# TensorE's unrolled program becomes a loop over four groups, run twice, with a new end

### What does this kernel compute?

```python
q = target_item @ W_q.T
k = history_sequence @ W_k.T
v = history_sequence @ W_v.T
q = q.reshape(B, NUM_HEADS, HEAD_DIM)
k = k.reshape(B, -1, NUM_HEADS, HEAD_DIM).transpose(0, 2, 1, 3)
v = v.reshape(B, -1, NUM_HEADS, HEAD_DIM).transpose(0, 2, 1, 3)
scores = jnp.einsum('bhd,bhld->bhl', q, k) / SCALE
m = (mask != 0)[:, None, :]
scores = jnp.where(m, scores, -jnp.inf)
attn = jax.nn.softmax(scores, axis=-1)
out = jnp.einsum('bhl,bhld->bhd', attn, v)
out = out.reshape(B, NUM_HEADS * HEAD_DIM)
return out @ W_o.T
```

### Which lines change?

TensorE's program for groups 0 to 6 becomes a loop of two turns over a body of four groups (`pe.Fori(0, 2)`), in which three blocks are run in one turn only, under a register `turn`. So that both turns read the same addresses and wait on the same constants, there is one `keys` and one `masked` tensor: ScalarE places the keys of group g+4 in place after the scores of group g, VectorE copies the second mask over the first ahead of group 4, and TensorE lowers seven semaphores at the end of the first turn. The weights of the last group's third unit have no buffer of their own any more. The first projection (groups 0 to 3) moves behind the loop, and groups 4 to 7 are projected together as the last matmuls. In the loop the scores of group 6 are no longer split around group 5's weighted sum; at the end the scores of B1 and C1 come earlier in TensorE's order, and VectorE's and ScalarE's orders are changed to go with it. The diff, cut:

```diff
+LOOPED = 4
...
 
-    PROJECTED = [(0, 4), (4, LAST), (LAST, GROUPS)]
...
         xT = [sb(f"xT{k}", [P, ROW]) for k in range(2)]
-        keys = [sb(f"keys{c}", [P, NB, CG * TILES, A, H, PAIR]) for c in range(CHUNKS)]
+        keys = sb("keys", [P, NB, CG * TILES, A, H, PAIR])
+        uT1 = sb("uT1", [P, NB * CG * TILES * H * PAIR])
         probs = [sb(f"probs{k}", [P, T, QUAD]) for k in range(2)]
         probsT = [sb(f"probsT{k}", [P, T, A, HB]) for k in range(2)]
...
         mask_in = sb("mask_in", [P, CHUNKS, L], I32)
-        masked = [sb(f"masked{c}", [P, T, PAIR, J], BF16) for c in range(CHUNKS)]
...
-            nc.gpsimd.memset(weights_end[:], 0.0).then_inc(weights_zeroed, 1)
-            make_masked(nc.gpsimd, 1).then_inc(masked_ready[1], 1)
-            pool.wait_ge(weights_zeroed, 3)
-
-            pool.wait_ge(masked_ready[1], 1)
+            make_masked(nc.gpsimd, masked_later, 1).then_inc(masked_later_ready, 1)
+            pool.wait_ge(weights_zeroed, 2)
+
+            pool.wait_ge(masked_later_ready, 1)
             for u in range(NU):
                 pool.wait_ge(probsT_ready, u + 1)
-                if 2 <= u < C1:
+                if 2 <= u <= A1:
 
                     pool.wait_ge(ctx_ready, u - 1)
-                copy_weights(nc.gpsimd.tensor_copy, u, pool_copies(u)).then_inc(weights_by_pool, 1)
+                copy_weights(nc.gpsimd.tensor_copy, u, pool_copies(u)).then_inc(
+                    weights_by_pool if u < WHOLE - 1 else late_by_pool, 1)
 
 
         @block.vector
...
-                nc.vector.transpose(probsT[u % 2][:, t0:t1].rearrange("p t a m -> p (t a m)"),
-                                    probs[u % 2][:, t0:t1].rearrange("p t j -> p (t j)")).then_inc(probsT_ready, 1)
+                if 2 <= u <= A1:
+
+                    dve.wait_ge(ctx_ready, u - 1)
+                nc.vector.transpose(probsT[g % 2][:, t0:t1].rearrange("p t a m -> p (t a m)"),
+                                    probs[g % 2][:, t0:t1].rearrange("p t j -> p (t j)")).then_inc(probsT_ready, 1)
                 if u < WHOLE:
                     nc.vector.reciprocal(inverse[:, u:u + 1], total[:, u:u + 1]).then_inc(inverse_ready, 1)
...
-
-                    dve.wait_ge(ctx_ready, u - 1)
                 copy_weights(nc.vector.tensor_copy, u, dve_copies(u)).then_inc(weights_by_dve, 1)
...
                 take_max(u - 1)
+                if u == LOOPED:
+                    dve.wait_ge(masked_later_ready, 1)
+                    nc.vector.tensor_copy(masked[:], masked_later[:]).then_inc(masked_ready, 1)
                 transpose_rows(u, 1)
                 transpose_probs(u - 1)
                 transpose_rows(u, 2)
             transpose_rows(A1, 0)
+            transpose_rows(A1, 1)
             take_max(WHOLE - 1)
-            transpose_rows(A1, 1)
+            transpose_rows(A1, 2)
             transpose_probs(WHOLE - 1)
-            transpose_rows(A1, 2)
             transpose_rows(B1, 3)
             take_max(A1)
             transpose_rows(B1, 4)
-            transpose_probs(A1)
             transpose_rows(B1, 5)
             transpose_rows(C1, 6)
+            transpose_probs(A1)
             take_max(B1)
             take_max(C1)
             dve.wait_ge(negmax_ready, NU)
...
+            def place_keys(g):
+                c, n0 = g // CG, g % CG * TILES
+                if g >= LOOPED:
+
+                    act.wait_ge(scores_ready, g - LOOPED + 1)
                 for a in range(A):
                     rows = slice(QUAD * a, QUAD * (a + 1))
                     last = nc.scalar.copy(
-                        keys[c][rows, :, n0:n1, a].rearrange("p b n h i -> p b h n i"),
-                        uT[c][rows].rearrange("p (b h n i) -> p b h n i", b=NB, h=H, i=PAIR)[:, :, :, n0:n1, :])
+                        keys[rows, :, n0:n0 + TILES, a].rearrange("p b n h i -> p b h n i"),
+                        uT[c][rows].rearrange("p (b h n i) -> p b h n i", b=NB, h=H, i=PAIR)[:, :, :, n0:n0 + TILES, :])
                 last.then_inc(keys_ready, 1)
 
             act.wait_ge(zeros_ready, 1)
...
-            for gc in range(1, CG):
-                place_keys(0, [gc])
+            for g in range(1, LOOPED):
+                place_keys(g)
+            nc.scalar.copy(warm[:], zeros[:, 0:1]).then_inc(early_keys_ready, 1)
             act.wait_ge(uT_ready, 2)
-            place_keys(1, range(CG))
 
             for u in range(WHOLE):
                 exponential(u)
@@ -478,25 +483,26 @@
                 if u >= 2:
                     copy_ctxT(u - 2)
                 spread_weights(u)
-            copy_y(0, ps_y)
+                if u + LOOPED < GROUPS:
+                    place_keys(u + LOOPED)
+            copy_y(0)
             exponential(A1)
             copy_ctxT(WHOLE - 2)
             spread_weights(A1)
-            normalize_ctx(WHOLE - 1)
             exponential(B1)
             exponential(C1)
             act.wait_ge(group_negmax_ready, 1)
             nc.scalar.activation(rescale[:], negmax[:, A1:NU], ACT.Exp, bias=group_negmax[:],
                                  scale=-1.0).then_inc(rescale_ready, 1)
             spread_weights(B1)
+            normalize_ctx(WHOLE - 1)
             spread_weights(C1)
             copy_ctxT(WHOLE - 1)
             act.wait_ge(ctx_ready, A1 + 1)
             act.wait_ge(factor_ready, 1)
             nc.scalar.activation(ctx_part[:], ctx_bank(A1), ACT.Copy, scale=factor[:, 0:1]).then_inc(part_scaled, 1)
-            copy_y(1, ps_y)
             copy_ctxT(LAST)
-            copy_y(2, ps_ctx[2])
+            copy_y(1)
...
                 g, t0, t1 = UNITS[u]
-                c, n0 = g // CG, g % CG * TILES
+                n0 = g % CG * TILES
                 cols = score_columns(u)
                 s0, s1 = pieces(u)[piece]
                 if piece == 0:
-                    if u < WHOLE or u == A1:
-                        pe.wait_ge(keys_ready, g + 1 if c == 0 else CG + 1)
...
-                held, base = weights_at(u)
+                held = weights[g % 2]
                 if half == 0:
                     if u == 0:
 
                         pe.wait_ge(outW_ready, 1)
-                    pe.wait_ge(weights_by_act, u + 1)
-                    pe.wait_ge(weights_by_pool, u + 1)
+                    if u < WHOLE - 1:
+                        pe.wait_ge(weights_by_act, (u + 1) % LOOPED + 1)
+                        pe.wait_ge(weights_by_pool, (u + 1) % LOOPED + 1)
+                    else:
+                        pe.wait_ge(late_by_act, u - WHOLE + 2)
+                        pe.wait_ge(late_by_pool, u - WHOLE + 2)
                     if dve_copies(u):
...
-                    pe.wait_ge(ctx_by_act, g + 1)
-                if g >= 1:
-
-                    pe.wait_ge(ctxT_copied, g)
+                    pe.wait_ge(ctx_by_act, g + 3 if g < 2 else g - 1)
+                pe.wait_ge(ctxT_copied, g + 3 if g < 2 else g - 1)
                 nc.tensor.transpose(ps_trans[:, 0:P], ctx_rows[g % 2][:], ident[:]).then_inc(ctxT_ready, 1)
 
...
@@ -624,34 +630,59 @@
             keep_busy(6, ps_y[:])
             pe.wait_ge(picks_ready, PAIR)
 
-            for u in range(WHOLE - 1):
-                scores(u, 0)
-                scores(u, 1)
-                if u >= 1:
-                    weighted(u - 1, 0)
-                    if u >= 2:
-                        transpose_ctx(u - 2)
-                    weighted(u - 1, 1)
-            scores(WHOLE - 1, 0)
-            weighted(WHOLE - 2, 0)
-            transpose_ctx(WHOLE - 3)
-            scores(WHOLE - 1, 1)
-            project(0, ps_y)
-            weighted(WHOLE - 2, 1)
+            pe.wait_ge(floor_set, 2)
+            pe.sem_inc(weights_by_act, 1)
+            pe.sem_inc(weights_by_pool, 1)
+            pe.sem_inc(ctx_by_act, 2)
+            pe.sem_inc(ctxT_copied, 3)
+
+            turn = pe.alloc_register("turn")
+            pe.reg_mov(turn, 0)
+            with pe.Fori(0, 2):
+                for u in range(LOOPED - 1):
+                    scores(u, 0)
+                    scores(u, 1)
+                    if u == 0:
+                        with pe.If_ne(turn, 0):
+                            weighted(LOOPED - 1, 0)
+                            transpose_ctx(LOOPED - 2)
+                            weighted(LOOPED - 1, 1)
+                    else:
+                        weighted(u - 1, 0)
+                        if u == 1:
+                            with pe.If_ne(turn, 0):
+                                transpose_ctx(LOOPED - 1)
+                        else:
+                            transpose_ctx(u - 2)
+                        weighted(u - 1, 1)
+                with pe.If_eq(turn, 0):
+                    scores(LOOPED - 1, 0)
+                    scores(LOOPED - 1, 1)
+                    weighted(LOOPED - 2, 0)
+                    transpose_ctx(LOOPED - 3)
+                    weighted(LOOPED - 2, 1)
+                    pe.sem_inc(keys_ready, -LOOPED)
```

(107 more changed lines are left out.)

12 lines of the change are left out of this document (3 added, 9 removed).

### What does the profiler show before the change?

One profiled execution on the slowest core, in us unless ns is written; L12 is line 12 of the kernel. 1 busy time (PEld: TensorE's weight loads), 2 busy tenths in 40 slices (PEclk: granted clock), 3 DMA queues, 4 the chain that ended last, 5 costly groups with the idle time before them and its releaser, 6 DMA issues.

```text
span 111.3 us, 3800 instructions; the slowest of 8 cores (108.7 to 111.3 us)
## 1 busy us (share of the span) xinstructions
PE 79.6 (72%) x1543; PEld 53.6 (48%) x1543; DVE 76.0 (68%) x88; ACT 44.0 (39%) x157; POOL 29.1 (26%) x88
## 2 busy tenths in 40 slices
PE   0359399803898669199797497893995985997852
PEld 0232224502386457147573385481844854885731
DVE  4607897687997986978697599859910297817620
ACT  3230069961703622045227020552063049467610
POOL 5504999001500510150033006000600033403200
PEclk9999999997699999859999959999599999999999
DMA  1989999999999999999999999999993000000000
GB/s 18 280 240 334 286 353 300 330 356 360 342 311 330 351 355 323 335 356 339 303 336 312 354 319 345 343 322 334 349 333 146 6 0 9 24 6 6 0 18 6
DMA packets 4640, 27.17 MB, mean 244 GB/s; under 512 B 528, under 2 KB 912, under 8 KB 1936
## 3 DMA queue, kind: packets, MB, share of 16 engines
q1 hardware_dynamic: 4624, 26.95, 73.4%
HBM read 26.81 MB, written 0.13 MB: 242 GB/s over the span
## 4 chain that ended last, share of the span: by engine, by line
DMA 37%; PE 34%; issue 10%; DVE 7%; ACT 5%; SPq 3%; DVEq 0%; ACTq 0%
DMA x<-hist 37%; PE ps_ctx L566 17%; PE ps_scores L535 7%; DVE xT L290 5%; ACT weights L201 4%; PE ps_scores L543 3%; SPq L224 2%; PE ps_ctx L573 2%; PE ps_y L596 2%; PE ps_trans L589 1%; PE ps_ctx L596 1%; DVE weights L201 1%; DVE probsT L304 1%; ACT ctxT L432 1%; PE ps_scores L524 0%
## 5 line engine op out<-in xcount | busy, mean ns | idle before, releaser
L290 DVE STREAM_TRANSPOSE xT<-x 128x2048 f32<-128x2048 f32 (+4 forms) x28 | 57.8, 2071 | 12.5 <-DMA x<-hist 12.2
L535 PE MATMUL ps_scores<-xT,keys 128*32 128x128 f32 (+4 forms) x544 | 27.3, 345 | 10.5 <-DVE xT L290 8.5
L566 PE MATMUL ps_ctx<-x,weights 128*32 128x128 f32 x760 | 28.0, 296 | 8.6 <-issue 5.0
L201 POOL COPY weights<-probsT 32x104 f32<-32x104 f32 (+2 forms) x60 | 15.7, 261 | 67.6 <-DVE probsT L304 65.5
L566 PEld LDWEIGHTS ps_ctx<-x,weights 128*32 128x32 f32 x760 | 22.5, 118 | 11.8 <-issue 10.8
L535 PEld LDWEIGHTS ps_scores<-xT,keys 128*32 128x32 f32 x544 | 16.5, 117 | 20.6 <-issue 17.7
L201 ACT COPY weights<-probsT 32x104 f32<-32x104 f32 (+2 forms) x78 | 20.7, 266 | 4.7 <-DVE probsT L304 3.8
L294 DVE TENSOR_REDUCE negmax<-ps_scores 128x1 f32<-128x417 f32 (+3 forms) x10 | 4.9, 493 | 14.3 <-PE ps_scores L543 12.9
L408 ACT ACTIVATE probs<-ps_scores,negmax 128x416 f32<-128x416 f32 (+3 forms) x10 | 5.4, 538 | 20.4 <-DVE negmax L294 20.4
L427 ACT ACTIVATE ctx_rows<-ps_ctx,inverse 128x128 f32<-128x128 f32 x7 | 2.6, 368 | 23.1 <-PE ps_ctx L573 23.1
L444 ACT COPY keys<-x 32x128 f32<-32x128 f32 (+1 forms) x20 | 7.4, 368 | 3.6 <-POOL keys L265 3.3
(11 more groups left out here) (66 smaller groups left out, 48.3 us busy)
## 6 DMA issues: line engine op xcount, KB each, us to landing
x<-hist SPq DMA_DIRECT2D x14, 1024.0 KB, 16.2
x<-hist SPq DMA_DIRECT2D x7, 1152.0 KB, 20.1
x<-hist SPq DMA_DIRECT2D x5, 512.0 KB, 10.1
x<-consts SPq DMA_DIRECT2D x1, 384.0 KB, 3.5
x<-hist SPq DMA_DIRECT2D x1, 384.0 KB, 11.5
x<-hist SPq DMA_DIRECT2D x1, 256.0 KB, 11.2
mask_in<-mask SPq DMA_DIRECT2D x1, 200.0 KB, 7.7
y<-y_out SPq DMA_DIRECT2D x1, 64.0 KB, 1.6
```

What stands on the lines that cost most here:

```text
L201: last = engine_copy(dst[QUAD * a:QUAD * (a + 1), t0 - base:t1 - base, tile, a, :], probsT[u % 2][QUAD * tile:QUAD * (tile + 1), t0:t1, a, :])
L290: nc.vector.transpose(xT[g % 2][:, c0:c1], x[k][:, c0:c1]).then_inc(xT_ready, 1)
L535: last = nc.tensor.matmul(ps_scores[u % 2][QUAD * tile:QUAD * (tile + 1), first:first + (full - s0) * QUAD], keys[c][:, b, n0 + tile].rear ...
L566: op = nc.tensor.matmul(ctx_bank(u)[QUAD * tile:QUAD * (tile + 1), :], held[:, t - base, tile].rearrange("p a m -> p (a m)"), x[g % XBUFS] ...
```

### What were the times without the change?

| | us |
|---|---|
| time, median of 3 runs (lowest to highest) | 113.66 (113.53 to 114.88) |
| time of the profiled execution | 112.89 |
| its span, slowest core (all cores) | 111.3 (108.7 to 111.3) |
| TensorE matmul busy, share | 79.6, 72% |
| VectorE busy, share | 76.0, 68% |
| ScalarE busy, share | 44.0, 39% |
| GpSimd busy, share | 29.1, 26% |
| chain that ended last: DMA, PE, issue, DVE, ACT | 37%, 34%, 10%, 7%, 5% |

### What was expected?

History transfers set the pace until 83 us, with TensorE's instruction fetches behind them. Gains 1.9 + 3.0 + 1.5 + 1.1 = 7.5 us, less 1.1, 2.5 and 0.3 (overlap with ScalarE's copies), leave 3.6: 113.7 to 110.1 us, range 106.5 to 117.5.

### What happened to the run time?

The edit saved 4.8% of the run time.

The kernel after took 108.39 us (median of 4 runs, 107.95 to 109.15) where the kernel before took 113.59 us beside it; the ratio is 0.952 with a 95% interval of 0.941 to 0.963. It is faster by 5.2 us. A median is over all runs of a kernel; a ratio compares only the runs that did not fall into a slower state of the chip. The profiled execution took 107.95 us, with spans of 103.5 to 106.4 us over the cores (before: 108.7 to 111.3).

What follows compares the result with a forecast made beforehand.

Steps and rivals of the forecast that it cites:

- unnamed pauses: TensorE restarts at 70.12 and 77.30 us after 1.30 and 1.91 us, read as instruction waits, slow because history fills DMA engines.
- The order around group 6: Second half of group 6's scores straight behind the first, not behind a wait for group 5's weights: 3.0 us gained.
- The standstills: TensorE's instruction waits go if the loop's code is held; only the last, 1.91 us, counts; transfers absorb the other.
- The skip out of the loop: TensorE leaving the loop: one wait for an instruction packet allowed as a cost, 2.5 us by estimate.
- The first projection: Now between the loop and the last group's scores on TensorE: a cost of 1.1 us.
- The end: Last unit's scores no longer wait for half a weighted sum, 1.5 us; projection between last two weighted sums goes, 1.1 us.
- The rival: No loop code held: jump back waits some 7 us, skips cost again; 117 us. Slower by over 2%: chance 0.32.

### Why the total came near and several of its terms did not

**The main cause.** The kernel is faster because TensorE's second turn runs on code that it already holds and so has no waits for instructions. With the two turns written out and nothing else changed, the kernel took 112.16 us instead of 108.39: 3.8 us, most of the 5.2 us gained. There the instruction queue brings 12 packets instead of 9, and standstills that no semaphore explains come back, 1.94 and 2.05 us in the slowest core, 126 matmuls apart. With the loop no core has a standstill of 0.4 us or more in the second turn after the jump back.

**The time.** Forecast were 110.1 us, in a range of 106.5 to 117.5; measured were 108.39 us. The direction and the reading of the unnamed pauses as waits for instructions were right. That the sum came within 1.7 us is in good part luck: 3.0 us were counted for an order that gave little or nothing, the loop was counted at 1.9 us and gave 3.8 or more, and 3.6 us of costs for a skip and a projection did not come.

**The order around group 6 was the step that failed.** Group 6's scores, whose second half had stood behind half of group 5's weighted sum, are now done whole, and that was to give 3.0 us. Splitting them again in the kernel after left 108.0 us, and making them whole in the kernel before left 113.71 us beside 113.8: nothing either way. Only with the turns written out was the whole order faster, 112.16 us against 113.19, with ranges that overlap. The forecast counted the 3.0 us between the two halves as saved, and VectorE's idle time ahead of the maximum (7.08 us) as a sign that the path waits there. But 1.5 us of the 3.0 us are half a weighted sum that has to be done ahead of the last group's scores in either order. Only the wait of 1.30 us for the weights could go, and with the scores whole TensorE waits 1.88 us for VectorE's last piece instead.

**The standstills were mis-sized.** The forecast counted 1.9 us, for the last of them, and let the transfers absorb the others. The loop was worth 3.8 us, and 5.2 us when measured with the other order of group 6 (113.19 against 108.0 us); no run with the loop took over 109.8 us (a run outside the four of the median), and none with the turns written out under 112.02. That the transfers absorb a pause was wrong even though they mostly ran on: on every core before and after the change the history was in at 84.0 to 84.5 us. What the pauses left was work still to do by then. Late scores make VectorE's maximum late, and that holds back the transposes behind it: VectorE stood idle ahead of the maxima of groups 4 to 6 for 8.0 us before, 5.4 us written out and 1.9 us after (medians of the cores), and the last group's first scores started at 90.1, 90.0 and 85.7 us. Only on the two slowest cores of the written-out kernel did the transfers end late as well, at 87.5 and 86.0 us.

Most cores also lost clock about the pauses: the granted clock was 0.65 to 0.80 in the slowest one of the written-out kernel, where 48 matmuls took 2.47 us instead of 1.52. How much of the 3.8 us is the wait itself and how much the lower clock that goes with it was not measured apart: the one core of the written-out kernel that kept full clock between 64 and 80 us had a span of 105.5 us against 107.4 to 110.5 in the others, but in the kernel before such a core was no faster than the rest, at 109.7 us.

**The skip out of the loop was mis-sized.** The forecast allowed 2.5 us for it; in the trace the projection behind the loop follows the last weighted sum without a gap (84.16 + 0.44 us, then 84.53), and no core has a pause there. The jump back took 1.09 us where the written-out kernel pauses 0.25 us at the same place. The long wait is at the first forward skip, 4.14 us, where TensorE had idled 4.66 us for VectorE before as well.

**The first projection cost nothing new.** The forecast took off 1.1 us for it, as it now stands between the loop and the last group's scores. It had stood ahead of those scores before the change too: it started at 88.12 us, and the scores at 91.93 us.

**The end.** The scores of the last unit ahead of half a weighted sum (1.5 us) and one projection less (1.1 us) were to give 2.6 us. From the first scores of the last group to its last ones the median core took 8.5 us before. After, the two cores that kept full clock took 7.6 us, and the six whose clock fell took 9.2 to 9.3 us; in the slowest core (85.70 to 94.87 us) the granted clock was 0.81 and 0.76, and 48 matmuls took 2.86 us. So 0.9 of the 1.5 us came where the clock held, and 0.7 us were lost where it fell. The two cores at full clock have the shortest spans of the kernel after, 103.5 and 103.9 us against 105.0 to 106.4. From the last scores to the last transpose the median core went from 6.9 to 6.3 us, so 0.6 us of the 1.1 came. Behind that transpose it gave 0.3 us back (3.97 to 4.25 us), and the slowest core 1.2 us (3.96 to 5.18 us): there SyncE waited 2.2 us for the last store, of 64 KB, where it had waited 1.1 us for one of 16 KB. All of the change but the loop and the order of group 6 left the kernel at a ratio of 0.992.

**The rival.** The forecast's strongest way to the other side, that nothing of the loop's code is held and the jump back costs some 7 us, fell with the 9 packets and the 1.09 us.

### What carries over to other kernels?

Pauses of the matmul engine that no semaphore explains, evenly spaced in instructions and nearly all while the DMA engines are full, were here waits for its program; a loop whose body is still held from the first turn removed them in the second, and the packets of the instruction queue tell whether it is. Price such a pause by following who waits for the late result: the stage can be bound by transfers, and the transfers can end on time, and the work left behind them is still longer. Before crediting a swap of two pieces of work on one engine, ask what waits for the first result before both are done.

### What did the runs show of the hardware?

A body of about 1,456 matmuls and weight loads (728 matmuls by the program, by estimate 5.7 packets at 3,086 / 12 = 257 instructions a packet) was still held when TensorE jumped back to its start, and the jump took 1.09 us with the DMA engines full. By the same estimate the whole program after, 1,091 matmuls as written, fills 8.5 packets, so the 9 leave no room for one brought twice. The Trainium skill, "Runtime: NRT & Kernel Launch", section "Instruction fetch mechanics", calls the instruction memory a FIFO (128 KiB on TensorE) in which a branch beyond the current two pages forces a fetch. The measurement decides here: the jump back went beyond two packets and brought none again. The forward skip in the first turn, over code not yet brought, does fit that sentence with its 4.14 us. The Trainium skill, "Advanced Engine Details and Errata", section "ISA Cache", gives lines of 256 instructions; the pauses 124 to 126 matmuls apart, with a weight load for each, agree with it.

That a bigger body would lose this was not tried. One pause came with the DMA engines idle: in the kernel before with group 6's scores whole, one core stood still for 1.74 us ahead of 88.24 us, 250 matmuls after the pause before it, at a DMA share of 0.00 to 0.01. Unexpected too was the fall of the clock in the stretch after 88 us in the kernel after (0.81 and 0.76 in the slowest core, after TensorE had idled 2.06 us for VectorE). All eight cores had that idle time and six fell; in the written-out kernel all had it too, and two fell, while in its slowest core the 48 matmuls after it took 1.52 us. What decides between the two stays open.
